# Gates multiplied into the expert gelus on GpSimd, one PSUM accumulation for all four experts of a half, and q, k and v made inside attention

**Profiler page.** How to read it: one execution, slowest core, us unless ns; L and a number is a source line. 1 busy time by engine, 2 the same in 40 slices (tenths; PEclk the granted TensorE clock), 3 DMA queues, 4 the chain that set the end, 5 groups by cost and what they waited for, 6 DMA issues and landing times. The chain is left out here.

```text
span 11118.9 us, 153823 instructions
## 1 busy us (share of the span) xinstructions
PE 9832.9 (88%) x49193; PEld 5175.5 (47%) x49193; DVE 7369.8 (66%) x11231; ACT 5647.4 (51%) x10509; POOL 4947.8 (44%) x4121
## 2 busy tenths in 40 slices
PE   4999997899999699999789999979999999999998
PEld 2455552355554255555235555434444444444444
DVE  4688884388886468888348888545555555555554
ACT  1566661266664156666136666335445444454454
POOL 0588881188885068888128888501111111111111
PEclk6899998699999589999869999979999999999999
DMA  0000000000000000000000000011211112112111
GB/s 11 0 0 0 0 0 18 0 0 0 0 0 5 13 0 0 0 0 0 18 0 0 0 0 0 5 36 26 33 25 29 30 25 34 25 25 35 24 26 23
DMA packets 67454, 129.99 MB, mean 12 GB/s; under 512 B 29792, under 2 KB 48896, under 8 KB 61184
## 3 DMA queue, kind: packets, MB, share of 16 engines
q1 hardware_dynamic: 67328, 128.39, 6.7%
HBM read 79.21 MB, written 48.22 MB: 11 GB/s over the span
## 5 line engine op out<-in xcount | busy, mean ns | idle before, releaser
L369 POOL TENSOR_TENSOR h_lo<-h,h_hi 128x392 f16<-128x392 f32 x1200 | 1340.7, 1119 | 2361.3 <-ACT h_hi L447 1595.4
L356 POOL TENSOR_TENSOR neg_inv<-neg_inv,neg_x 128x480 f32<-128x480 f32 x1200 | 1784.3, 1487 | 80.2 <-DVE neg_inv L609 80.2
L497 PE MATMUL ps<-h_hi,to_recon_hi 128*128 128x392 f16 x4800 | 1584.7, 330 | 20.0 <-POOL h_lo L369 8.4
L497 PE MATMUL ps<-nu_hi,to_h_hi 128*128 128x392 f16 x4800 | 1586.2, 330 | 15.6 <-DVE nu_lo L615 15.2
L497 PE MATMUL ps<-nu_lo,to_h_hi 128*128 128x392 f16 x4800 | 1584.3, 330 | 0.0
L497 PE MATMUL ps<-h_lo,to_recon_hi 128*128 128x392 f16 x4800 | 1583.3, 330 | 0.0
L497 PE MATMUL ps<-nu_hi,to_h_lo 128*128 128x392 f16 x4800 | 1583.3, 330 | 0.0
L497 PE MATMUL ps<-h_hi,to_recon_lo 128*128 128x392 f16 x4800 | 1583.0, 330 | 0.0
L363 POOL TENSOR_TENSOR h<-h,hsum 128x392 f32<-128x392 f32 x1200 | 1423.6, 1187 | 216.1 <-DVE hsum L636 216.1
L606 DVE SCALAR_TENSOR_TENSOR prod<-ps,guess 128x480 f32<-128x480 f32 x1200 | 787.9, 657 | 740.8 <-ACT guess L415 725.0
L1439 DVE TENSOR_REDUCE neg_max<-ps 112x1 f32<-112x112 f32 (+6 forms) x1344 | 820.1, 622 | 552.9 <-PE ps L1126 540.8
(11 more groups left out here) (209 smaller groups left out, 15283.8 us busy)
## 6 DMA issues: line engine op xcount, KB each, us to landing
q_stack<-q_dram SPq DMA_DIRECT2D x192, 147.0 KB, 7.4
k_stack<-k_dram SPq DMA_DIRECT2D x192, 147.0 KB, 8.2
q_dram<-q_parts SPq DMA_DIRECT2D x96, 147.0 KB
k_dram<-k_parts SPq DMA_DIRECT2D x96, 147.0 KB
xin<-in_x_dram SPq DMA_DIRECT2D x8, 1176.0 KB, 11.0
y_dram<-xin SPq DMA_DIRECT2D x8, 1176.0 KB, 5.7
yt<-y_dram SPq DMA_DIRECT2D x32, 294.0 KB, 12.0
out_dram<-o SPq DMA_DIRECT2D x32, 294.0 KB, 2.6
```

Of the source, the lines that this page charges most:

```text
L356: nc.gpsimd.tensor_tensor(neg_inv[:, u % RING], neg_inv[:, u % RING], neg_x[:, q, g], ALU.mult).then_inc(nu_done, 1)
L369: nc.gpsimd.tensor_tensor(h_lo[:, q, g], h[:, q, g], h_hi[:, q, g], ALU.subtract).then_inc(h_lo_done, 1)
L497: last = nc.tensor.matmul(out(n), w[:, n], a(n), start=(t == 0), stop=(t == len(terms) - 1), skip_group_check=True)
```

**Old kernel.**

| what | value |
|---|---|
| median of three executions | 11120.48 us |
| the profiled execution | 11120.67 us, its span 11118.9 us |
| mean granted TensorE clock | 0.927 |
| busy over the whole span | PE 88%, DVE 66%, ACT 51%, POOL 44% |
| table load ahead of the MLP's gelus (L969), two turns running | at 8015.97 and at 8134.48 us |
| 7000 to 11000 us, 31 turns: ScalarE idle before probT of 336, 224 and 112 columns | 117.1, 54.9 and 38.9 us |
| same: weight loads of the transposed scores (L1148) waiting for probT | 236.3 us |
| same: ScalarE waiting for gate_bc's matmul (L1269) | 177.1 us |
| same: VectorE's mix (L1551), 448 and 336 columns | 675 and 554 ns |
| same: GpSimd's addition (L947), 448 and 336 columns | 1127 and 890 ns |
| in the turn shown, both halves of ScalarE's q copy and k copy | 0.88 and 0.86 us |
| in the turn shown, TensorE's q matmuls (L1103) and k matmuls (L1106) | 1.56 us, and 0.73 and 0.92 us |

**Computes.**

```python
def layernorm(v): return (v - mean(v)) / sqrt(var(v) + eps)          # over the 96 channels
def nnmf_conv(x, w):                                                 # x: (32, 96, 28, 28)
    h = 1 / 96
    for _ in range(25):
        nu = x / max(conv2d(h, wt, groups=6), EPS)
        h = h * conv2d(nu, wp, groups=6)
        h = h / max(sum_channels(h), EPS)
    return h
x = x + nnmf_conv(max(layernorm(x), EPS), Wc)
t = tokens(x)                                                        # 32 images x 784 tokens x 96
t = t + gelu(layernorm(t) @ w_fc1 + b_fc1) @ w_fc2 + b_fc2           # hidden size 384
u = layernorm(t)
q, k, v = (u @ W for W in (Wq, Wk, Wv))                              # 6 heads of 16
t = t + softmax(causal(q @ k.T / 4)) @ v @ Wp.T + bp
u = layernorm(t)
p = softmax(u @ gate_w + gate_b)                                     # 4 experts
g = top2(p); g = g / (sum(g) + 1e-9)
for e in range(4):
    t = t + g[e] * (gelu(u @ w1[e] + fb1[e]) @ w2[e] + fb2[e])       # hidden size 384
```

**Patch.** The units are taken half by half instead of expert by expert. GpSimd multiplies each chunk of the gelu's output by its token's gate, broadcast over 128 partitions, and the twelve output matmuls of a half accumulate in one bank; one more matmul adds the gated biases from the eight gate rows, and VectorE adds t2 from PSUM into o. VectorE's mixes and GpSimd's additions go. The gate rows are spread over the partitions in two groups of four, the first ahead of unit 0's outputs, and the inputs of unit 1 are issued ahead of the gate transposition. The transposed maxima go to the banks 5 and 4 instead of the output bank.

The q and k matmuls move into attention as side steps, with their copies and remainders; v is made right after attention and copied by ScalarE, as is t_prev. Three of the MLP's six first-layer matmuls of the next turn stand in the tail.

```diff
-    pick = sb("pick", [2 * EXPERTS, EXPERTS, C], F16)
+    pick = sb("pick", [2 * EXPERTS, EXPERTS, P], F16)
+    gate_rows_wide = sb("gate_rows_wide", [2 * EXPERTS, HW])
...
-    gate_bc = sb("gate_bc", [C, EXPERTS, HW])
-    mixed = sb("mixed", [C, 2, HT])
+    gate_bc = sb("gate_bc", [P, EXPERTS, HW])
+    fb2_rows = sb("fb2_rows", [2 * EXPERTS, C])
...
+        (fb2_rows[0:EXPERTS, :], fb2), (fb2_rows[EXPERTS:2 * EXPERTS, :], fb2),
...
-    EUNITS = [(e, hh) for e in range(EXPERTS) for hh in range(2)]
+    EUNITS = [(e, hh) for hh in range(2) for e in range(EXPERTS)]
...
     side = lambda t: ps[0:C, 6 + t, 0:NS[t]]
-    q_bank = lambda t: ps[0:C, t, 0:NS[t]]
-    k_bank = lambda t: ps[0:C, 2 + t, 0:NS[t]]
+    q_bank = k_bank = side
...
     PE_SIDE = {0: ("mean", ln2, 0), 1: ("mean", ln2, 1), 9: ("var", ln2, 0), 10: ("var", ln2, 1),
-               22: ("mean", ln1, 0), 23: ("mean", ln1, 1), 31: ("var", ln1, 0), 32: ("var", ln1, 1), 46: ("back", None, 0)}
+               18: ("q", None, 0), 19: ("q", None, 1), 24: ("k", None, 0), 25: ("k", None, 1),
+               30: ("mean", ln1, 0), 31: ("mean", ln1, 1), 39: ("var", ln1, 0), 40: ("var", ln1, 1), 51: ("back", None, 0)}
     DVE_SIDE = {1: ("centre", ln2, 0), 2: ("centre", ln2, 1), 12: ("refine", ln2, 0), 14: ("refine", ln2, 1),
-                23: ("centre", ln1, 0), 24: ("centre", ln1, 1), 34: ("refine", ln1, 0), 37: ("refine", ln1, 1), 48: ("normalise", None, 0)}
-    ACT_SIDE = {13: ("guess", ln2, 0), 14: ("guess", ln2, 1), 34: ("guess", ln1, 0), 35: ("guess", ln1, 1),
-                40: ("affine", ln1, 0), 42: ("affine", ln1, 1)}
+                22: ("q", None, 0), 23: ("q", None, 1), 28: ("k", None, 0), 29: ("k", None, 1),
+                31: ("centre", ln1, 0), 32: ("centre", ln1, 1), 44: ("refine", ln1, 0), 47: ("refine", ln1, 1), 54: ("normalise", None, 0)}
+    ACT_SIDE = {13: ("guess", ln2, 0), 14: ("guess", ln2, 1), 22: ("q", None, 0), 23: ("q", None, 1), 28: ("k", None, 0), 29: ("k", None, 1),
+                43: ("guess", ln1, 0), 44: ("guess", ln1, 1), 49: ("affine", ln1, 0), 51: ("affine", ln1, 1)}
+    V_BANKS = (3, 2)
+    TURN_BANKS = (PV_BANKS[1], PV_BANKS[0])
+
+
+
+    TURN_AFTER = HALF_TILES + 1
+    BANK_BACK = TURN_AFTER + 4
...
                     for s, (e, hh) in enumerate(EUNITS):
                         lo, w = HALVES[hh]
-                        pool.wait_ge(mixed_done, E.at(len(EUNITS), s + 1))
-                        if s >= 2:
-
-                            pool.wait_ge(o_done, E.at(len(EUNITS), s - 1))
-                        before = t2 if e == 0 else o
-                        nc.gpsimd.tensor_tensor(o[:, lo:lo + w], before[:, lo:lo + w], mixed[:, hh, 0:w], ALU.add).then_inc(o_done, 1)
+                        pool.wait_ge(gate_bc_done, E.at(len(EUNITS), s + 1))
+                        for f in range(FC):
+                            pool.wait_ge(egelu_done, E.at(len(EUNITS) * FC, FC * s + f + 1))
+                            part = hid[:, s % 2, f, 0:w]
+                            nc.gpsimd.tensor_tensor(part, part, gate_bc[:, e, lo:lo + w], ALU.mult).then_inc(gated_done, 1)
...
+                rows = slice(HEADS * (lo // TT), HEADS * ((lo + w) // TT))
+                act.wait_ge(v_ps_done, m.at(2, hh + 1))
+                nc.scalar.activation(v[:, rows, 0:HD], ps[0:TT, V_BANKS[hh], 0:C * (w // TT)].rearrange("p (r d) -> p r d", d=HD), ACT.Copy).then_inc(v_done, 1)
+
+            def keep_t(m):
+                nc.scalar.activation(t_prev[:, :], t_sb[:, :], ACT.Copy).then_inc(t_kept, 1)
...
-                        if s == 0:
-                            for g, (eg, hg) in enumerate(EUNITS):
+                        if s < 2:
+                            for g, (eg, hg) in list(enumerate(EUNITS))[EXPERTS * s:EXPERTS * (s + 1)]:
                                 lo, w = HALVES[hg]
                                 act.wait_ge(gate_bc_ps_done, E.at(len(EUNITS), g + 1))
-                                nc.scalar.activation(gate_bc[:, eg, lo:lo + w], ps[0:C, GATE_BANKS[g % len(GATE_BANKS)], 0:w], ACT.Copy).then_inc(gate_bc_done, 1)
+                                nc.scalar.activation(gate_bc[:, eg, lo:lo + w], ps[:, GATE_BANKS[g % len(GATE_BANKS)], 0:w], ACT.Copy).then_inc(gate_bc_done, 1)
...
+                    elif step == "q" and has(k, 2):
+                        if t == 0:
+                            act.wait_ge(q_stored, A.at(16 * PARTS, 16 * PARTS))
+                        q_hi(Q, t)
+                    elif step == "k" and has(k, 2):
+                        if t == 0:
+                            act.wait_ge(k_stored, A.at(16 * PARTS, 16 * PARTS))
+                        k_hi(Q, t)
+                if has(k, 2):
+                    for hh in range(2):
+                        v_copy(Q, hh)
                 for t, (lo, w) in enumerate(HALVES):
                     act.wait_ge(attnT_ps_done, A.at(2, t + 1))
                     nc.scalar.activation(attnT[:, lo:lo + w], ps[0:C, PV_BANKS[t], 0:w], ACT.Copy).then_inc(attnT_done, 1)
                 if has(k, 2):
-                    act.wait_ge(q_stored, A.at(16 * PARTS, 16 * PARTS))
-                    for t in range(2):
-                        q_hi(Q, t)
+                    act.wait_ge(t2_done, A.at(2, 2))
+                    keep_t(Q)
                 for t in range(2):
                     ln_square_step(nc, act, ln3, t, NS[t], A.at(2, 0))
-                if has(k, 2):
-                    act.wait_ge(k_stored, A.at(16 * PARTS, 16 * PARTS))
-                    for t in range(2):
-                        k_hi(Q, t)
                 for t in range(2):
...
+                if f == 0:
+                    pe.wait_ge(yn_done, m.at(2, hh + 1))
+                if hh:
+
+                    pe.wait_ge(gelu_done, m.at(2 * FC, f + 1))
+                nc.tensor.matmul(ps[:, f, 0:w], w_fc1_sb[:, f * P:(f + 1) * P], yn[:, lo:lo + w], start=True, stop=True).then_inc(fc1_done, 1)
...
             def k_half(m, t):
+                pe.wait_ge(q_rest_done, m.at(2, t + 1))
                 nc.tensor.matmul(k_bank(t), wk_sb[:, :], halves(tn)[t], start=True, stop=True).then_inc(k_ps_done, 1)
...
-                    last = nc.tensor.matmul(ps[0:TT, PV_BANKS[hh], C * c:C * (c + 1)], tn[:, TT * t:TT * (t + 1)], wv_sb[:, :], start=True, stop=True)
+                    last = nc.tensor.matmul(ps[0:TT, V_BANKS[hh], C * c:C * (c + 1)], tn[:, TT * t:TT * (t + 1)], wv_sb[:, :], start=True, stop=True)
...
-                nc.tensor.transpose(ps[0:HALF_TILES, OUT_BANK, 0:TT], neg_max[:, HALF_TILES * half:HALF_TILES * (half + 1)],
+                nc.tensor.transpose(ps[0:HALF_TILES, TURN_BANKS[half], 0:TT], neg_max[:, HALF_TILES * half:HALF_TILES * (half + 1)],
...
@@ -1138,10 +1165,13 @@
                     pe.wait_ge(max_rows_loaded, m.at(2 * 16 * PARTS, 16 * PARTS))
                 elif i == TRIO_UNITS:
                     pe.wait_ge(max_rows_loaded, m.at(2 * 16 * PARTS, 2 * 16 * PARTS))
-                if i < 4 and scoreT_bank(i) == OUT_BANK:
-
-                    pe.wait_ge(max_split, m.at(2, 2))
-                elif i >= 4:
+                if i < 4:
+                    if scoreT_bank(i) == OUT_BANK:
+                        if has(m.k, 0):
+                            pe.wait_ge(o_done, Image(m.k, 0).at(2, 2))
+                        else:
...
                     pe.wait_ge(v_done, m.at(2, 2))
+
+                    pe.wait_ge(max_split, m.at(2, 2))
                 elif i == TRIO_UNITS:
 
...
                 def expert_out(s, f):
                     e, hh = EUNITS[s]
-                    if f == 0 and s:
-
-                        pe.wait_ge(mixed_done, E.at(U, s))
-                    pe.wait_ge(egelu_done, E.at(U * FC, FC * s + f + 1))
-                    mm = nc.tensor.matmul(ps[0:C, OUT_BANK, 0:NS[hh]], w2_sb[:, e, f], hid[:, s % 2, f, 0:NS[hh]], start=(f == 0), stop=(f == FC - 1))
+                    if f == 0 and e == 0 and hh:
+
+                        pe.wait_ge(o_done, E.at(2, 1))
+                    pe.wait_ge(gated_done, E.at(U * FC, FC * s + f + 1))
+                    mm = nc.tensor.matmul(ps[0:C, OUT_BANK, 0:NS[hh]], w2_sb[:, e, f], hid[:, s % 2, f, 0:NS[hh]], start=(e == 0 and f == 0), stop=False)
                     if f == FC - 1:
+                        if e == EXPERTS - 1:
+                            lo, w = HALVES[hh]
+                            if hh == 0:
+                                pe.wait_ge(rows_wide_done, E.at(1, 1))
+                            mm = nc.tensor.matmul(ps[0:C, OUT_BANK, 0:w], fb2_rows[:, :], gate_rows_wide[:, lo:lo + w], start=False, stop=True)
                         mm.then_inc(efc2_done, 1)
...
-                    nc.tensor.matmul(ps[0:C, GATE_BANKS[g % len(GATE_BANKS)], 0:w], pick[:, e, :], gate_rows[:, lo:lo + w],
+                    nc.tensor.matmul(ps[:, GATE_BANKS[g % len(GATE_BANKS)], 0:w], pick[:, e, :], gate_rows[:, lo:lo + w],
...
+                        if j == BANK_BACK:
+
```

(143 more changed lines are left out.)

7 lines of the change are left out of this document (1 added, 6 removed).

**Effect.** New time over old: 1.0494, so slower.

The changed kernel takes 11675.87 us (11669.21 to 11676.92, four executions) against 11120.99 us: a ratio of 1.0494, with a 95% interval from 1.0476 to 1.0512. It is slower by some 555 us.

What follows compares the result with a forecast made beforehand. TensorE, busy some 9 of 10 us, was taken to bound the kernel by its gaps and clock. Terms -3 + 2.5 - 3 + 1.3 + 0.5 = -1.7 us a turn, times 31, gave 11,060 us, range 10,940 to 11,170.

Steps and rivals of the forecast that it cites:

- strongest risk: Behind the gates, the first unit's longer stall keeps TensorE's clock low, 3 us more per turn; near 11,200 us; slower 0.19.
- Attention takes over the q and k work: plus 2.5 us.: Attention: 1.74 us of ScalarE copies and 3.2 us of matmuls, inserted into a ScalarE-TensorE lockstep, lengthen a turn by 2.5 us.
- the bad case: Attention pays all of its 5 us and the clock stays low behind the gates; kernel near 11,200 us; slower 0.19.
- The gelu chain is then limited by its table load: 3 us less a turn.: Tail: with half the first layer earlier and q, k, v, t_prev work gone from between, 3 us less a turn.
- Experts: minus 3, plus 1.3, plus 0.5.: Experts, per turn: most neg_max and max_parts waits go, minus 3 us; bias matmuls plus 1.3; first unit's stall plus 0.5.

Runs made afterwards that it cites:

- the gating alone: Kernel before plus GpSimd's gate multiplies, common bank, bias matmul, split gate spread and maxima in banks 5 and 4; q, k, v, t_prev and first layer unmoved: 11081.58 us.
- later gates: Changed kernel with two VectorE copies of outT onto itself in the chain that makes the gates, some 50 us ahead of the experts' end: 11454.43 us.

**Why the prediction was wrong.**

The forecast was a gain of about 60 us from five terms, with 11,170 us as its upper bound; the time was 11675.87 us.

**The main cause was missing from the sum.** The prediction's sum has no term for a clock that falls in attention. Of the 18.8 us that a turn lost, 13.2 us are TensorE's clock. In every second turn it falls to half (1.2 GHz) where attention begins and stays there for some 70 us; attention and tail then take 89.4 us instead of 63.1 us, with the same instructions. Neither half of the change makes this turn after turn by itself: the gating alone took 11081.6 us, with one turn of 132.7 us, the moves of q, k, v, t_prev and first layer without the gating 11326.0 us, with none over 125 us. Small changes of the timing shorten or thin out the low stretches: two useless VectorE copies in the gate chain, some 50 us ahead of attention, made the kernel 221 us quicker (11454.4 us), a doubled reduction with a longer idle wait made it 253 us quicker (11423.1 us), and twelve superfluous matmuls 342 us quicker (11334.1 us). Both copies and reduction add only delay. And with the first layer put back, of two turns running whose MLP, gates and experts agreed within 0.05 us, one attention kept the full clock (62.55 us) and the next did not (71.94 us). So how long the clock stays down hangs on when the turn comes; that is concluded from these runs, and what sets it is not known. The prediction did name a low clock as its strongest risk, but looked for it behind the gates, where the clock was seen to be low before. There it cost less: the experts took 47.5 us in one turn and 51.8 us, at a clock of 0.87, in the other, where with the gating alone they took 47.8 us in nearly every turn, so about 1.9 us a turn, nearly all of the 2.1 us that the gating had gained.

**"Attention takes over the q and k work: plus 2.5 us."** The mechanism was right as far as it went (work put into attention lengthens it), the term mis-sized: it is 5.3 us at full clock, about the 5 us that the prediction held for the bad case. The timeline of the quick turn has the parts (start, us, engine; in brackets the idle time before):

```profile
8186.77 0.24 PEld L1129 LDWEIGHTS ps<-tn,wq_sb 96*96 96x96 f32 x2 [1.07 <-DVE tn L1451]
8186.77 1.56 PE L1129 MATMUL ps<-tn,wq_sb 96*96 96x448 f32 x4 [0.83 <-DVE tn L1451]
...
8190.83 1.56 PE L1133 MATMUL ps<-tn,wk_sb 96*96 96x448 f32 x4
...
8195.47 1.06 DVE L130 TENSOR_TENSOR lny_centred<-yt,ps 96x448 f32<-96x448 f32 x2 [1.15 <-PE ps L92]
...
8197.54 0.23 PEld L1197 LDWEIGHTS ps<-probT,v 112*32 112x32 f32 x6 [1.43 <-DVE outT L1496]
```

The q and k matmuls are 1.56 us each, 3.1 us together, and ahead of the first the weight load waits 1.07 us (the matmul 0.83 us) for the norm that feeds them. The rest is a wait that the prediction did not count: the first norm's centring now comes right ahead of the copy of outT on VectorE, so that TensorE's products with v wait for it, their weight load 1.43 us and the matmul 1.11 us. The kernel before has no such wait. With the waits of the matmuls this comes to 5.1 us; attention without the tail went from 45.9 to 50.9 us, and the tail became 0.3 us longer. With q, k, v and t_prev where they were, and the gating kept, attention and tail took 58.95 us and the kernel 11081.6 us; with them moved and the first layer left alone 62.5 us at full clock and 11281.4 us.

**"The gelu chain is then limited by its table load: 3 us less a turn."** It was not less. From the last exponential to the table load of the gelus there were 11.8 us before (8122.68 to 8134.48) and 12.1 us after (8213.81 to 8225.95). With the first layer put back too, so that neither its matmuls nor those of q and k stood there, it was still 11.6 us (8153.85 to 8165.46): the work of q and k had been no bound. What stays in all three is the chain of turning back, projection, mean, centring, square and first guess, and v (1.61 us) took the place of q. The norm that the experts need did come earlier, as forecast: its refinement begins 0.93 us ahead of the table load, where it had begun 2.59 us behind it. But behind the table load the first layer's move did harm:

```profile
8225.02 0.62 DVE L1448 SCALAR_TENSOR_TENSOR lnu_work<-ps,lnu_guess 96x448 f32<-96x448 f32 x1 [2.51 <-ACT lnu_guess L118]
...
8225.95 1.28 ACT L977 ACT_TABLE_LOAD   x1
...
8227.93 3.73 PE L1118 MATMUL ps<-yn,w_fc_sb 96*128 96x336 f32 x6 [3.65 <-ACT hid L977]
...
8231.45 3.13 PE L1125 MATMUL ps<-hid,w_fc_sb 128*96 128x448 f32 x6
```

With the first three matmuls done early TensorE has nothing to do until the first gelu, 3.65 us, and in that time its clock falls to half (1.00 from 8224 to 8226 us, 0.51 from 8226 to 8228 us, 0.50 in the next 4 us); the six matmuls of the second layer's first half take 3.13 us here instead of the 2.42 us of before. MLP and gates take 10.6 us at a clock of 0.70. With the first layer put back and all else kept they took 8.43 us at 1.00. So moving q, k and v had freed 1.7 us of the 10.1 us, and moving the first layer took it back.

**"Experts: minus 3, plus 1.3, plus 0.5."** The sum of -1.2 us was of the right sign: with the gating alone the experts took 47.8 us instead of 49.9 us, so 2.1 us less, and that kernel, at 11081.6 us, is 0.3% faster than before. That it came near is in part luck, as its parts were not as given. Groups by shape of the changed kernel, 7000 to 11600 us:

```profile
L955 POOL TENSOR_TENSOR hid<-hid,gate_bc 128x448 f32<-128x448 f32 x372 | 411.8, 1129 | 1728.3 <-ACT gate_bc L1058 1535.1 <-ACT hid L1053 191.3
...
L1151 PEld LDWEIGHTS ps<-k_stack,q_stack 96*112 96x112 bf16 x1920 | 252.0, 134 | 387.9 <-issue 177.4 <-DVE neg_max L1475 113.8 <-ACT gate_bc L1058 19.4
...
L1274 PEld LDWEIGHTS ps<-hid,w_sb 128*96 128x96 f32 x1488 | 209.6, 178 | 127.0 <-POOL hid L955 92.3 <-issue 22.4
```

The waits for neg_max did not go: 113.8 us, where they had been 88.8 us over about as many turns. A new wait of the weight loads for GpSimd's products is 92.3 us, 3.0 us a turn, as good as all in unit 0 (1.80, 0.70 and 0.46 us in the turn of 8225.95 us), where the prediction had 0.5 us for the first unit. The wait for max_parts ahead of expert outputs, 25.8 us before, is gone. GpSimd's 1129 ns per multiply was forecast at 1.13 us.

The Trainium skill, "TensorE: Matmul & The Clock Gate", section "What's actually happening", says that the slow clock is the rest state and that activity takes the throttle off. The fall within the 3.65 us without matmuls agrees with that. The 70 us at half clock do not: the records have TensorE busy in 8.00 of 8.00 us (8024 to 8032 us) and the clock did not rise. The same page warns, in "Seeing it yourself", that the trace's events of the clock gate were seen to be unreliable on trn2, and that the gate was seen stuck at a quarter of the clock for more than 50 us. Here the clock is at a half and not at a quarter, and the instructions' own times bear the records out, 1.72 us against 1.09 us for the same six products, so it is the clock and not its record.

What stays open: why the clock falls where attention begins, and what keeps it from rising for 3 us in one turn and 70 us in another. The q and k work in attention is not needed for it: in the first turn of the kernel with the gating alone the clock was at half for 44 us.

**What to carry to other kernels.**

Before judging a change by its time, look at the granted clock by stretch in several turns running. If turns with the same instructions differ, add a microsecond of useless work somewhere else and time it again: if that makes the kernel quicker, the difference hangs on timing, and the change is better judged by its stretches at like clock as well as by the time (here +5.3 us in attention; -2.1 us in the experts, with the gating alone). A change of several parts is best timed part by part; here one part gained 0.3% and the other lost 1.8%, and together they lost 4.9%.

Work put into a stage in which two engines wait for each other can cost its full length there and more: 3.1 us of matmuls cost 5 us here. The tail that it leaves need not become shorter, here 12.1 us against 11.8 us. And filling a gap with matmuls that stood behind a later wait can move the gap: here TensorE waited 3.65 us for the first gelus.

**What the runs showed of the hardware.**

- In the changed kernel and all six experiments the clock fell to half some 8 to 11 us behind the table load ahead of the exponentials, in some turns or in all, and came back after 3 to 4 us (twelve matmuls more; gating alone; moves alone), 7 us (later gates; first layer put back), 10 us (longer idle time), 27 us (first layer put back; later gates), 44 us (one turn of the gating alone) or 70 us (the change; one turn of the later gates), for nearly the same instructions. In the kernel before it did not fall there.
- Turns can alternate before any change too: in the kernel before, MLP and gates took 10.99 us at a clock of 0.84 in one turn and 9.29 us at 1.00 in the next.
- At half clock the stretch of attention and tail does not double: 89.4 us against 63.1 us. ScalarE's and VectorE's busy time in it stays as it was, 36.5 and 29.7 us against 35.3 and 29.5 us.
- The patterns are strict: 125.27 and 147.80 us alternate to within 0.1 us over 27 turns, and in the kernel with later gates four turns of 125.2, 126.0, 125.3 and 135.4 us repeat from the third turn on.
